# Three recurrent steps to a group, another order of the gates, and another order of the token stage

### What does this kernel compute?

```python
# tokenizer: x_flat (b, 4096, 256)
base_out = silu(x_flat) @ W_base.T + b_base
spline   = sigmoid(x_flat[..., None] * bases)             # 3 bases for each feature
h = concat([base_out + spline_flat @ W_spline.T + b_spline, txt], axis=1)   # 4608 tokens

# linear attention on u = layernorm(h)
q, k, v = rmsnorm(u, g_pre) @ w_qkv                       # 4 heads of 32
k, v    = concat memory of 4; q = softmax(q, features) * scale; k = softmax(k, tokens)
h = h + rmsnorm((k v^T)^T q @ w_out + b_out, g_out) + u

# LSTM on layernorm(h), one step for each token
gates = x @ W_ih.T + b_ih + b_hh + h_prev @ W_hh.T        # i, f, g, o
c = sigmoid(f) * c + sigmoid(i) * tanh(g)
h_t = sigmoid(o) * tanh(c)
# after it: prefix and suffix sums of gated h_t, added to the residual
```

### What was edited?

Recurrence: a group has three steps instead of two, so an input product has 216 columns instead of 144 and there are 1920 instead of 2880; a third of the next group's 48 input products follows each step. As 56 is no multiple of 3, a group now spans the end of the warm-up, and one more row of the input, a copy made by GpSimd, serves it. The state's products come in another order: input and candidate gates of both halves first, then forget and output gates of the first half, then those of the second. ScalarE and VectorE follow that order.

Token stage: the tokens of an image chunk are projected in the iteration before the one that normalizes them, and so image work begins in the first iteration. The first loads are those of the image and of the spline weights, the latter in three pieces with a semaphore each; scaling and splitting of weights is spread over engines in another way; GpSimd's preparation of the LSTM weights is spread over other iterations.

```diff
-GROUP = 2
+GROUP = 3
 # loads
+            sp.dma_start(hbase[:], bases).then_inc(hbase_in, 16)
+            load_x(0)
+            for j in SPLINES:
+                sp.dma_start(wsp32[:, j], w_spline[:, j]).then_inc(wsp_in[j], 16)
+            sp.dma_start(wba[:], w_base).then_inc(wba_in, 16)
+            for dst, src in ((gpre[:], g_pre), (wqkv32, w_qkv)):
+                sp.dma_start(dst, src).then_inc(wqkv_in, 16)
+            load_text(CI)
...
+            load_x(1)
+            load_text(CI + 1)
+            load_x(2)
 # GpSimd, token stage
+            pool.tensor_scalar(wba[:], wba[:], 0.5 * W_SCALE, None, ALU.mult).then_inc(wba_ready, 1)
+            pool.wait_ge(wba_ready, 1)
+            splines_low(0)
+            split = 0
             for i in range(C):
-                if CT <= i + 1 < C:
-                    splines_low(i + 1 - CT)
+                if 1 <= i < CI:
+                    splines_low(i)
...
-                if i == CT:
-                    last_feature_out()
-                if CT + 2 <= i < CT + 2 + SPLIT:
-                    split_step(i - CT - 2)
-            for n in range(C - CT - 2, SPLIT):
+                if 2 <= i < 2 + HALVES:
+                    last_feature_out(i - 2)
+                elif i >= 2 + HALVES:
+                    for _ in range(1 if i < CI else 2):
+                        split_step(split)
+                        split += 1
+            for n in range(split, SPLIT):
                 split_step(n)
 # TensorE, token stage
             for i in range(C + 1):
-                k = i - CT
+                k = i - 1
                 if 0 <= k < CI:
 # VectorE, token stage
+            def spline_weights(n):
+                j = SPLINES[n]
+                flat = "p h e -> p (h e)"
+                dve.wait_ge(wsp_in[j], 16)
+                dve.tensor_scalar(wsp32[:, j].rearrange(flat), wsp32[:, j].rearrange(flat), 0.5 * W_SCALE, None, ALU.mult)\
+                    .then_inc(wsp_step, 1)
+                dve.wait_ge(wsp_step, 2 * n + 1)
+                dve.tensor_copy(wsp[:, 0, j], wsp32[:, j]).then_inc(wsp_step, 1)
+                dve.wait_ge(wsp_step, 2 * n + 2)
+                dve.tensor_tensor(wsp[:, 1, j], wsp32[:, j], wsp[:, 0, j], ALU.subtract).then_inc(wsp_ready, 1)
...
+            spline_weights(0)
+            image_parts(0)
+            spline_weights(1)
+            spline_weights(2)
...
+                if i < CI:
+                    image_parts(i)
...
+                if CT <= i < C:
+                    take(i - CT)
+                if 0 <= c < C:
                     rows_low(c)
 # ScalarE, recurrence
                 for h in range(HALVES):
                     act.wait_ge(gi_psum[h], t + 1)
                     gate_gi(h, s, k, S).then_inc(i_ready[h], 1)
+                for h in range(HALVES):
                     act.wait_ge(fo_psum[h], t + 1)
                     gate_fo(h, s, k, S).then_inc(cin[h], 1)
 # TensorE, recurrence
-                    for b in BLOCKS[len(BLOCKS) * k // GROUP:len(BLOCKS) * (k + 1) // GROUP]:
-                        x_block(t // GROUP + 1, *b)
+                    for work in X_WORK[len(X_WORK) * k // GROUP:len(X_WORK) * (k + 1) // GROUP]:
+                        x_matmul(grp, *work)
...
+            GI, FO = (0, 1), (2, 3)
...
                 reach(pe, h1_out[0], t)
-                for part in HIGH:
-                    for half, m in EARLY:
-                        mm(part, 0, half, m)
+                products(HIGH, 0, 0, GI + FO)
+                products(HIGH, 0, 1, GI)
                 reach(pe, h1_out[1], t)
-                for part in HIGH:
-                    for m in range(4):
-                        mm(part, 1, 0, m)
+                products(HIGH, 1, 0, GI)
+                products(HIGH, 1, 1, GI)
                 reach(pe, h2_out[0], t)
-                for half, m in EARLY:
-                    mm(LOW, 0, half, m)
+                products((LOW,), 0, 0, GI)
+                products((LOW,), 0, 1, GI)
                 reach(pe, h2_out[1], t)
...
+                products((LOW,), 1, 0, GI).then_inc(gi_psum[0], 1)
+                products((LOW,), 1, 1, GI).then_inc(gi_psum[1], 1)
+                products(HIGH, 1, 0, FO)
+                products((LOW,), 0, 0, FO)
+                products((LOW,), 1, 0, FO).then_inc(fo_psum[0], 1)
+                products(PARTS, 0, 1, FO)
+                products(PARTS, 1, 1, FO).then_inc(fo_psum[1], 1)
                 next_group(t)
 # VectorE, recurrence
                 for h in range(HALVES):
                     dve.wait_ge(i_ready[h], t + 1)
                     i_times_g(h, par, S).then_inc(cin[h], 1)
+                for h in range(HALVES):
                     dve.wait_ge(cin[h], 2 * t + 2)
                     new_c(h, par, S).then_inc(c_new[h], 1)
```

More of the change, by code:

```diff
@@ L169, in token_phase @@
         hbase_in = sem("hbase_in")
-        wsp_in = sem("wsp_in")
+        hbase_ready = sem("hbase_ready")
+        wsp_in = [sem(f"wsp_in{j}") for j in range(NB)]
+        wba_in = sem("wba_in")
+        wba_ready = sem("wba_ready")
+        wqkv_in = sem("wqkv_in")
+        wqkv_step = sem("wqkv_step")
+        gpre_ready = sem("gpre_ready")
+        wqkv_ready = sem("wqkv_ready")
+        bias_rows_in = sem("bias_rows_in")
+        wsp_step = sem("wsp_step")
+        wsp_ready = sem("wsp_ready")
+        whh_in = sem("whh_in")
         weights_in = sem("weights_in")
@@ L173, in token_phase @@
         consts = sem("consts")
-        prep = sem("prep")
+        tok_bias_ready = sem("tok_bias_ready")
         bias_psum = sem("bias_psum")
@@ L179, in token_phase @@
         x_in = [sem("x_in0"), sem("x_in1")]
-        txt_in = sem("txt_in")
+        txt_in = [sem(f"txt_in{c}") for c in range(CT)]
         tanh_ready = sem("tanh_ready")
@@ L274, in load_x, with load_text @@
                 sp.dma_start(xc[k % 2][:], x[:, chunk(k)].rearrange("(h p) n -> p h n", p=P)).then_inc(x_in[k % 2], 16)
-            for c in range(CI, C):
-                sp.dma_start(rows[:, tiles(c), :], txt[chunk(c - CI), :].rearrange("(t p) d -> p t d", p=P))\
[L278 to L284, removed]
+            sp.dma_start(hbase[:], bases).then_inc(hbase_in, 16)
[3 more added lines that the diff above has]
+            sp.dma_start(wba[:], w_base).then_inc(wba_in, 16)
+            def load_text(c):
+                sp.dma_start(rows[:, tiles(c), :], txt[chunk(c - CI), :].rearrange("(t p) d -> p t d", p=P))\
+                    .then_inc(txt_in[c - CI], 16)
+            for dst, src in ((gpre[:], g_pre), (wqkv32, w_qkv)):
+                sp.dma_start(dst, src).then_inc(wqkv_in, 16)
+            load_text(CI)
+            for dst, src in ((bias_rows[0:1, 0, :], b_spline), (bias_rows[0:1, 1, :], b_base)):
+                sp.dma_start(dst, src).then_inc(bias_rows_in, 16)
             load_x(1)
[L286 to L289, removed]
+            load_text(CI + 1)
+            load_x(2)
             sp.dma_start(staged[:, 1], w_ih).then_inc(lstm_in, 16)
@@ L294, in _ @@
             sp.dma_start(hh_bias[:], b_hh).then_inc(lstm_in, 16)
-            sp.wait_ge(prep, 2)
+            sp.wait_ge(wqkv_ready, 1)
             sp.dma_start(gate_bias, b_ih).then_inc(lstm_in, 16)
-            for k in range(2, CI):
+            load_x(3)
+            sp.dma_start(staged[:, 0], w_hh).then_inc(whh_in, 16)
+            for dst, src in ((wo, w_out), (mk, mem_k), (mv, mem_v), (bo, b_out.broadcast_to([P, E])),
+                             (go, g_out.broadcast_to([P, E]))):
+                sp.dma_start(dst[:], src).then_inc(weights_in, 16)
+            for k in range(4, CI):
                 load_x(k)
-                if k == 4:
+                if k == 7:
                     sp.wait_ge(bias_sum, 1)
@@ L326, in _, with last_feature_out @@
                     .then_inc(consts, 1)
[L327 to L333, removed]
+            def last_feature_out(k):
+                pool.wait_ge(lstm_in, 4 * 16)
+                w = staged[:, 1, k].rearrange("p m c -> p (m c)")
+                pool.tensor_tensor(w, w, wlast, ALU.subtract).then_inc(last_out, 1)
+                if k == 0:
+                    pool.tensor_tensor(gate_bias, gate_bias, hh_bias[:], ALU.add).then_inc(bias_sum, 1)
             STEPS = 6
@@ L342, in split_step @@
                 half = slice(4 * (1 - step % 2), 4 * (2 - step % 2))
+                if n == 0:
+                    pool.wait_ge(whh_in, 16)
                 if n == HALVES * STEPS:
@@ L391, in _ @@
                 pool.memset(wun[i][:, :, E - 1:E], 1.0).then_inc(pad_set, 1)
[L392 removed]
+            pool.memset(xr[:, :, :, 0:LSEG, 0:1], 0.0).then_inc(pad_set, 1)
             for j in range(-2, N):
@@ L439, in splines @@
                         rows_high(c)
-            act.wait_ge(prep, 1)
+            act.wait_ge(hbase_ready, 1)
             splines(0, -1)
-            rows_high(0)
-            act.wait_ge(w_scaled, HALVES + 1)
```

(117 more changed lines are left out.)

10 lines of the change are left out of this document (3 added, 7 removed).

### What does the profiler show before the change?

How to read it: one execution, slowest core, us unless ns; L and a number is a source line. 1 busy time by engine, 2 the same in 40 slices (tenths; PEclk the granted TensorE clock), 3 DMA queues, 4 the chain that set the end, 5 groups by cost and what they waited for, 6 DMA issues and landing times.

```text
span 681.2 us, 24803 instructions; the slowest of 8 cores (677.4 to 681.2 us)
## 1 busy us (share of the span) xinstructions
PE 615.7 (90%) x10364; PEld 562.9 (83%) x10364; DVE 489.4 (72%) x1578; ACT 364.0 (53%) x1207; POOL 272.7 (40%) x437
## 2 busy tenths in 40 slices
PE   0879999999698958999999999999999999999783
PEld 0667888888586747999999999999999999999733
DVE  3767888888536975767767777677677777777794
ACT  4566887886426984444444444444444444444484
POOL 2576777777634532222222222222222222222284
PEclk9998999999799977999999999999999999999997
DMA  8500111110000000000000000000000000000005
GB/s 189 167 18 16 32 32 32 33 32 1 1 1 0 2 0 2 3 3 3 3 3 4 3 3 3 3 4 3 3 3 3 3 4 3 3 3 3 3 1 141
DMA packets 12115, 13.19 MB, mean 19 GB/s; under 512 B 1624, under 2 KB 11230, under 8 KB 11744
## 3 DMA queue, kind: packets, MB, share of 16 engines
q1 hardware_dynamic: 12000, 11.56, 6.5%
HBM read 9.20 MB, written 2.36 MB: 17 GB/s over the span
## 4 chain that ended last, share of the span: by engine, by line
PE 55%; DVE 3%; issue 1%; POOL 1%; ACT 1%; DVEq 0%; ACTq 0%; POOLq 0%
PE g L1133 28%; PE g L1106 27%; DVE cpair L1237 1%; DVE w L1290 1%; PE g L1177 1%; DVE inc L1299 0%; DVE inc L1295 0%; POOL sums L1008 0%; POOL sums L1014 0%; DVE cpair L1232 0%; DVE hop L1246 0%; ACT gi L1032 0%; ACT incs L1067 0%; ACT tc L1040 0%; ACT sums L1072 0%
## 5 line engine op out<-in xcount | busy, mean ns | idle before, releaser
L1133 PE MATMUL g<-hop,whh 128*128 128x72 f16 x5712 | 206.8, 198 | 1.8 <-DVE hop L1242 1.4
L1106 PE MATMUL g<-xr_words,wih 128*128 128x144 f16 x2880 | 204.8, 228 | 3.2 <-PEq L75 3.2
L1133 PEld LDWEIGHTS g<-hop,whh 128*128 128x128 f16 x5712 | 191.7, 100 | 14.1 <-DVE hop L1242 1.8
L1106 PEld LDWEIGHTS g<-xr_words,wih 128*128 128x128 f16 x2880 | 185.9, 99 | 3.6 <-issue 3.6
L1032 ACT ACTIVATE gi<-g 128x144 f32<-128x144 f32 x240 | 70.3, 293 | 144.8 <-PE g L1133 143.7
L1237 DVE TENSOR_TENSOR_SCAN cpair<-fo,cpair 128x144 f32<-128x144 f32 x240 | 109.8, 458 | 10.5 <-ACT fo L1035 2.2
L1232 DVE SCALAR_TENSOR_TENSOR cpair<-gi 128x72 f32<-128x72 f32 x240 | 53.3, 222 | 86.0 <-ACT gi L1032 86.0
L922 POOL TENSOR_TENSOR hid<-fo,tc 128x72 f32<-128x72 f32 x128 | 49.6, 387 | 153.9 <-ACT tc L1040 153.9
L1040 ACT ACTIVATE tc<-cpair 128x72 f32<-128x72 f32 x240 | 64.3, 268 | 69.3 <-DVE cpair L1237 69.3
L922 POOL TENSOR_TENSOR warm_h<-fo,tc 128x72 f32<-128x72 f32 x112 | 42.6, 380 | 134.0 <-ACT tc L1040 134.0
L1242 DVE SCALAR_TENSOR_TENSOR hop<-fo,tc 128x72 f16<-128x72 f32 x240 | 64.6, 270 | 13.2
(11 more groups left out here) (159 smaller groups left out, 760.7 us busy)
## 6 DMA issues: line engine op xcount, KB each, us to landing
xc<-x SPq DMA_DIRECT2D x16, 256.0 KB, 2.8
out<-inc SPq DMA_DIRECT2D x9, 256.0 KB, 4.6
xr_words<-w_hh SPq DMA_DIRECT2D x1, 1024.0 KB
xr_words<-w_ih SPq DMA_DIRECT2D x1, 1024.0 KB
wun_both<-w_spline SPq DMA_DIRECT2D x1, 768.0 KB
rows<-txt SPq DMA_DIRECT2D x2, 256.0 KB, 3.6
ekT_both<-w_ih SPq DMA_DIRECT2D x1, 512.0 KB
squares<-w_qkv SPq DMA_DIRECT2D x1, 384.0 KB, 6.4
```

The costliest lines, as they stand in the source:

```text
L1106: mm = pe.matmul(out, wih[:, wp, kc, m, :], xr[:, xp, kc, l0:l0 + GROUP, k0:k0 + S], start=(g == 0 and kc == 0 and (wp, xp) == PARTS[0]), ...
L1133: return pe.matmul(gates(s, half, m // 2)[:, m % 2, k, :], whh[:, part[0], kc, half * 4 + m, :], hop[:, par, part[1], kc, :], start=False, ...
```

### What were the times without the change?

| | |
|---|---|
| time, median of 3 runs | 684.4 us (683.78 to 712.91) |
| time of the profiled execution | 683.06 us, span 681.2 us on the slowest core |
| cores | 677.4 to 681.2 us |
| PE busy | 615.7 us (90%), 10364 matmuls |
| PEld busy | 562.9 us (83%) |
| DVE busy | 489.4 us (72%) |
| ACT, POOL busy | 364.0 us (53%), 272.7 us (40%) |
| chain that ended last | PE 55% of the span, in two lines: state products 28%, input products 27% |

### What did the forecast say?

The prediction took each recurrence step to be bound by the chain gates, cell scan, tanh, state, narrowly over TensorE; 684 us less 13.5 (recurrence) and 5 (token stage) gave 666 us, range 655 to 678.

### What happened to the run time?

The kernel now needs 1.6% less time.

The kernel takes 672.81 us (671.76 to 673.41) where the kernel before took 684.09 us on the same chip: ratio 0.9838, 95% interval 0.9826 to 0.985, so 1.6% faster. The forecast was 666 us, range 655 to 678. The profiled cores span 665.8 to 670.4 us (677.4 to 681.2 before).

What follows compares the result with a forecast made beforehand.

Steps and rivals of the forecast that it cites:

- Bound by the chain, by a narrow margin: Recurrence step: gates, cell scan, tanh, state set its time by a small margin over TensorE, which waits 0.12 us.
- 0.13 us for each step: Recurrence: first state some 0.25 us earlier removes the 0.12 us gap; with 0.02 us from input products, times 118 steps, 15 us.
- The deduction of 1.5 us: End of the recurrence: three steps instead of two run without input products to cover the chain, less about 1.5 us.
- TensorE's new order as the source of the gain: State's products: input and candidate gates finish after about 28 products instead of 43, so both i*g precede the scans.
- 0.02 us from wider input products: Recurrence step: 16 input products of 216 columns replace 24 of 144, saving fixed costs of about 0.02 us.
- 5 us from the token stage: Token stage: TensorE starts some 5 us earlier, the hole at 42 to 50 us may shrink; 5 us net.
- this loss: End of token stage: one iteration without image products moves there, where TensorE already idles 4 of 10 us.

### Why was the prediction right, and where it was mis-sized?

A gain of 18 us was forecast, and 11.3 us came: inside the range, but 1.6%, where "faster by over 2%" had been given a chance of 0.69 and "within 2%" 0.27. The errors did not cancel, they all went one way. By the two traces the recurrence gave 12.1 us where 13.5 were forecast, the token stage none of its 5 us (0.4 us were lost up to the recurrence of the slowest core), and 0.9 us were lost behind the recurrence.

**Bound by the chain, by a narrow margin: right, and the main cause.** The forecast read from the weight loads, not from the matmuls, that TensorE waited about 0.12 us in each of 119 steps for the first state. The cause of the 11.3 us is that this wait went away, and most of it went because ScalarE and VectorE take the gates in another order. With that order alone, and TensorE's order as before, the kernel took 672.7 us, with the full change 672.8 us, before it 684.1 us; with everything but the new order, 683.7 us. In the recurrence alone this order gave 9.4 of 12.4 us (385.8 us before, 376.4 us with it, 373.4 us with TensorE's order too; medians of the eight cores). In the old order the first state's write stood in VectorE's queue behind a scan of the other half (tanh ready at 402.56, write from 402.79). With the two i*g (input gate times candidate) first and the two scans back to back, the write begins 0.03 us after its tanh, and write and second scan both end 0.09 us earlier in the step. Which of the two engines needs the new order was not tested. A second witness lies in the two traces, in the loads of the input products late in the recurrence, first before, then after:

```profile
560.63 1.54 PEld L1106 LDWEIGHTS g<-xr_words,wih 128*128 128x128 f16 x24
...
563.80 1.54 PEld L1106 LDWEIGHTS g<-xr_words,wih 128*128 128x128 f16 x24
```

```profile
560.91 1.47 PEld L1151 LDWEIGHTS g<-xr_words,wih 128*128 128x128 f16 x16
...
564.00 1.47 PEld L1151 LDWEIGHTS g<-xr_words,wih 128*128 128x128 f16 x16
```

In the second half an input product takes longer (1.54 us instead of 1.51 for the 24 loads before; 1.47 instead of 1.43 for the 16 after). Before, the period stayed at 3.17 us all the same; after, it went from 3.04 to 3.08 us (the mean; 3.09 between the rows shown). A time that doesn't move when TensorE's work grows isn't TensorE's. The last steps say the same: without input products a step takes 3.17 us before, as long as any other, and 2.82 and 3.01 us after. So the chain was the limit before, and after the change it lies about 0.07 us under TensorE's 3.08 us there.

**0.13 us for each step: right early, too much late.** It was 0.13 us in the first half and 0.09 us in the second (3.17 to 3.08), where TensorE itself needs more. The 118 periods together became 13.5 us shorter (374.9 to 361.4 us) where 15 us were forecast, and the whole recurrence of the slowest core 12.1 us where 13.5 us were. The deduction of 1.5 us had the right size by luck, and the wrong place: not the three last steps, which are no longer than others, but the first group. It has 64 input products of 216 columns instead of 72 of 144 ahead of the first state's products, and lasts 8.7 us instead of 7.2 us on that core.

**TensorE's new order as the source of the gain: wrong alone, 3.0 us on top.** The forecast gave the credit to input and candidate gates of both halves that finish after 28 products instead of 43 (in the program before it is 39: 14 + 8 + 7 + 4 + 6), so that the two i*g come ahead of the scans. VectorE has them ahead without it. That order alone made the kernel slower, 687.9 us, and the recurrence 390.3 us: it wants the low parts of the state after 24 instead of 29 products, 0.8 us into a step, while the old chain delivers the last of them at 0.83 us, and the state's products stretch from 1.72 to as much as 1.87 us. That they stretch because they wait for this part fits, but no run isolates it. On top of the other engines' order it brings the first scan from 2.00 to 1.84 us after the start of a step and takes the period from 3.08 to 3.04 us in the first half; in the second, where TensorE itself needs 3.08 us, it adds next to nothing. The recurrence is 3.0 us shorter for it on the median core (376.4 to 373.4 us). The kernel's time does not show them: in the two profiled executions, with the same token stage, the latest core began its recurrence at 259.8 us with both orders and at 256.9 us without TensorE's.

**0.02 us from wider input products: right in size, and without effect on the time.** With groups of two and the rest of the change the period is 3.06 us instead of 3.04 and the kernel takes 671.5 us; the recurrence takes 374.7 instead of 373.4 us, hardly more than the 0.9 us by which two kernels with the same recurrence differ. With groups of three and the old gate order the kernel takes 683.7 us and only the wait grows. A fixed cost for each product is there: 16 of 216 columns start over 1.49 us and 24 of 144 over 1.50 us, where columns at 2.4 GHz alone make 1.44 us both times. The Trainium skill, "TensorE: Matmul & The Clock Gate", "Wait — 56ns, not 53.3ns?", gives about 2.5 ns for each matmul beside its columns; these blocks agree (62.5 ns for 144 columns are 60 + 2.5, 93 ns for 216 are 90 + 3).

**5 us from the token stage: wrong, about none.** With the old token stage and the new recurrence the kernel took 671.9 us. TensorE's first image product did move, from 22.5 to 11.5 us. The timeline of the kernel after, at the last iterations (the transposes of queries, L577, close an iteration of TensorE):

```profile
164.78 0.39 PE L577 MATMUL bank<-ident,qt 128*128 128x128 f32 x2
167.81 0.66 PE L593 MATMUL bank<-ident,un 128*128 128x128 f32 x4 [2.65 <-DVE un L808]
170.04 1.46 PE L617 MATMUL bank<-unT,wqkv 128*128 128x256 f16 x6 [1.57 <-DVE unT L745]
...
173.66 0.39 PE L577 MATMUL bank<-ident,qt 128*128 128x128 f32 x2
```

and the same two closing rows of the kernel before:

```profile
163.85 0.39 PE L546 MATMUL bank<-ident,qt 128*128 128x128 f32 x2
...
173.23 0.39 PE L546 MATMUL bank<-ident,qt 128*128 128x128 f32 x2
```

At 164.78 us TensorE is 0.9 us behind the kernel before and has the products of one more image chunk behind it, which are 5.7 us of its time (156.66 to 159.49 and 159.96 to 162.79 us in the iteration that ends there). So it is almost 5 us ahead. Then comes the iteration that has no image products any more, and it takes 8.9 us, against 9.4 us for the full one of before: TensorE waits 2.65 us for the normalized rows and 1.57 us for their low parts, and does the rest at a lower clock (0.67 in 170 to 180 us). Those rows come from a chain through VectorE, GpSimd and ScalarE, and an iteration without image products beside that chain is no shorter: the last two take 8.9 and 9.3 us (at the lower clock), the three ahead of them, with image products, 8.3 to 8.8 us. Work that started earlier at the head was work that had covered this chain at the tail. This reading rests on the two traces; no run removed the tail's chain. The forecast named this loss, but its net of 5 us left next to nothing for it.

On a typical core something is left: the recurrence starts at 256.2 us (median of the eight cores) after and 258.2 us before. But the time is that of the slowest core, and that core, core 5, started it at 259.79 us. It was 3.1 us behind core 0 already when it closed the first iteration with queries (38.12 against 34.99 us): the first image chunk's last twelve spline products took it 2.74 us instead of 1.49, and the twelve of the bias 2.76 us instead of 1.47, between the waits at the head, where TensorE stands idle now and then for weights and rows. Another 1.5 us went in the next iteration, at a granted clock of 0.81 (10.0 against 8.5 us). In the profiled executions of the five kernels with the new token stage the latest core started the recurrence between 256.9 and 261.2 us, against 259.4 us in both kernels with the old one, so what that stage is worth to the time changes from one profiled execution to the next.

### What carries over to other kernels?

Look for a hidden wait in the weight loads before the first product of a step, not in matmuls whose ends are modelled: gaps of 0.11 us there, 119 times, pointed to a recurrence that became 12 us shorter. Take their size as rough, and the period of the step as the measure. Where two halves share one in-order vector queue, ask what stands ahead of the first result that another engine waits for: doing both cheap producers first and the two long operations back to back gave 9.4 of the recurrence's 12.4 us, while the matmul order that seemed to be the point lost 4.5 us alone and gave 3.0 us on top. When the time is that of the slowest of several cores, compare the changed stage by itself as well: the total hid those 3.0 us. And when independent work is moved from the tail of a pipeline to its head, check which chain it covered at the tail.

### What did the runs show of the hardware?

Two things of TensorE's clock, both in the kernel after. First, the same twelve products on the slowest core, 5, and on core 0, by the timelines of either:

```profile
20.52 2.76 PE L602 MATMUL bank<-wsp,ones 128*128 128x256 f16 x12
```

```profile
19.45 1.47 PE L602 MATMUL bank<-wsp,ones 128*128 128x256 f16 x12
```

On core 5 they run at half the pace, as at 1.2 instead of 2.4 GHz, while the granted clock is recorded as 1.00 in 18 to 24 us: here the record does not fit the durations. Before the four products ahead of them, core 5 had stood idle for 1.15 us and core 0 for 2.41 us.

Second, a clock between the two levels. The windows of a core of either die, core 0 and then core 4, TensorE alone (stretch, length, busy, granted clock, DMA share, GB/s):

```profile
36.00:40.00 4.00, 4.00 (x34) 1.00 0.09 28
```

```profile
36.00:40.00 4.00, 4.00 (x28) 0.81 0.02 4
```

All of cores 4 to 7 are granted 0.81 of 2.4 GHz from 36 to 48 us, in the middle of unbroken work, and all of cores 0 to 3 keep 1.00. Core 5 takes 10.0 us for the iteration from 38.12 to 48.10 us, and core 0 takes 8.5 us for it (34.99 to 43.46 us). The Trainium skill, "TensorE: Matmul & The Clock Gate", "Part 1: The HAM clock gate", describes a current limiter that takes all cores of a die to 13/16 (0.8125); the level, and that one whole die shows it, agree with it. Why the recurrence, with TensorE busy from 300 to 600 us on all eight cores, was granted 1.00 stays open.
